# C matrices projected once with their taps added on VectorE, and the inputs' scaling and decaying moved

### Which function is being tuned?

```python
zxbcdt = u @ in_proj_w.T
z, xBC, dt = ...                    # 256, 768 and 8 columns
dt = softplus(dt + dt_bias)         # the second direction's flipped in time
xc = conv_general_dilated(xBC^T, conv_w, padding=3 before, one group a channel) + conv_b
x, BC = split(silu(xc^T))           # B and C: 128 channels for each direction

def ssd(x * dt, A * dt, B, C, chunk=128):
    Y_diag = einsum('bcln,bcsn,bhcls,bcshp->bclhp', C, B, Lmat, x)
    states = einsum('bcln,bhcl,bclhp->bchpn', B, decay_states, x)
    ...                             # states carried from chunk to chunk
    Y_off  = einsum('bcln,bchpn,bhcl->bclhp', C, states, exp(A_cs))
    return Y_diag + Y_off
```

### What does the change do?

The four blocks of x and B keep the folded convolution (FOLDED = 4). The two blocks of C are projected once, by three matmuls each, with plain weights that stand behind those of z. ScalarE takes the last tap with the bias out of the bank (mx_tap), VectorE adds the other three from shifted views of the bank, two blocks in turn (mx_taps, six instructions a sequence), and ScalarE puts SiLU on the result in place (mx_tapped). The gate projection takes the bank when the taps have been read.

xtm is gone. VectorE multiplies the turned x in the bank by dt, all chunks and both directions in four instructions of 128x512 a sequence (mx_inputs), into a buffer that holds a whole sequence. The product with the decay is made on GpSimd (mx_decayed), one or two units ahead. The preparation of the folded taps is made for four blocks.

```diff
 CONV_ORDER = [XA, XB, BF_, BB_, CF_, CB_]
+FOLDED = 4
+DIRECT = 6 - FOLDED
+TAPPED = (TAPS - 1) * DIRECT
+PLAIN = INNER + DIRECT * P
...
-        wc = sb("wc", [P, 2 * TAPS * CONV])
-        wc_hi, wc_lo = (wc[:, n * TAPS * CONV:(n + 1) * TAPS * CONV].rearrange("p (k n) -> p k n", k=TAPS).bitcast(F32R)
-                        for n in range(2))
-        wz_hi = sb("wz_hi", [P, INNER], F32R)
-        wz_lo = sb("wz_lo", [P, INNER], F32R)
+        wc = sb("wc", [P, 2 * TAPS * FOLDED * P])
+        wc_hi, wc_lo = (wc[:, n * TAPS * FOLDED * P:(n + 1) * TAPS * FOLDED * P].rearrange("p (k n) -> p k n", k=TAPS)
+                        .bitcast(F32R) for n in range(2))
+        wz_hi = sb("wz_hi", [P, PLAIN], F32R)
+        wz_lo = sb("wz_lo", [P, PLAIN], F32R)
+        w_plain = w_in[:, INNER:INNER + CONV].rearrange("p (g n) -> p g n", n=P)[:, CF_::CB_ - CF_, :]
+        tapc = sb("tapc", [P, DIRECT, TAPS])
...
-        xtm = [sb(f"xtm{q}", [P, NT, INNER]) for q in range(2)]
...
-        xdt = sb("xdt", [P, 2, INNER])
+        xdt = [sb(f"xdt{q}", [P, 2, NT, INNER]) for q in range(2)]
...
         rooms = {True: iter([front[:, q * NT * TOP * D:(q + 1) * NT * TOP * D] for q in range(2)]),
-                 False: iter([wc[:, q * NT * TOP * D:(q + 1) * NT * TOP * D] for q in range(6)])}
+                 False: iter([wc[:, q * NT * TOP * D:(q + 1) * NT * TOP * D] for q in range(FOLDED)]
+                             + [xdt[q][:, 0, :, :].rearrange("p c n -> p (c n)") for q in range(DIRECT)])}
         pair = [next(rooms[q in POOL_SUMS]).rearrange("p (t k w) -> p t k w", t=NT, k=TOP) for q in range(B)]
...
-        loads_w = [(w_in[:, 0:INNER + CONV + 2 * HEADS], w_inT), (taps, conv_w.partition_broadcast(P))]
+        loads_w = [(w_in[:, 0:INNER + CONV + 2 * HEADS], w_inT), (taps[:, :, 0:3 * P], conv_w[:, 0:3 * P].partition_broadcast(P)),
+                   (taps[:, :, 3 * P:], conv_w[:, BB_ * P:(BB_ + 1) * P].partition_broadcast(P))]
...
             for b in range(1, B):
                 load_x(b, ld_x)
+            with nc.allow_non_contiguous_dma(reason="a few taps, each to a partition of its own"):
+                for q, one in enumerate(CONV_ORDER[FOLDED:]):
+                    sp.dma_start(tapc[:, q, :], conv_w[:, one * P:(one + 1) * P].rearrange("k p -> p k")).then_inc(ld_k, 16)
...
             def mx_conv(n, j):
                 free = ((gm_r, 2 * n - 1), (gm_r, 2 * n), (sk_r, 2 * n + 1), (sk_r, 2 * n + 2),
-                        (tm_r, 4 * n + 1), (tm_r, 4 * n + 2), (cv_r, 8 * n + 5), (cv_r, 8 * n + 6))[j]
+                        (xdt_r, 4 * n + 2), (xdt_r, 4 * n + 4), (tap_v, TAPPED * (n + 1) - 1), (tap_v, TAPPED * (n + 1)))[j]
                 pe.wait_ge(*free)
                 ps = ring_ps[j % 2]
                 if j == 0:
                     pe.wait_ge(uh_r, n)
-                if j < 6:
+                if j < FOLDED:
                     cols = conv_cols(j)
                     if n == 1:
                         pe.wait_ge(taps_lo, j + 1)
                     hi, lo = ([w[:, k, cols] for k in range(TAPS)] for w in (wc_hi, wc_lo))
                     first = 0
                 else:
-                    cols = slice((j - 6) * P, (j - 5) * P)
+                    at = j - 6 if j >= 6 else CT + j - FOLDED
+                    cols = slice(at * P, (at + 1) * P)
                     if n == 1:
-                        pe.wait_ge(wz_r, 1)
+                        pe.wait_ge(wz_r, 2)
                     hi, lo = [wz_hi[:, cols]], [wz_lo[:, cols]]
                     first = TAPS - 1
...
-                pe.wait_ge(xdt_r, 8 * n + u + 1)
+                pe.wait_ge(xdt_r, 4 * n + 4)
                 pe.wait_ge(m_r, 8 * n + u + 1)
                 for h in range(HEADS):
                     ct, row = h // 2, h % 2 * HDIM
-                    mm = nc.tensor.matmul(y_ps[ct][row:row + HDIM, first:last], xdt[:, u % 2, h * HDIM:(h + 1) * HDIM],
+                    mm = nc.tensor.matmul(y_ps[ct][row:row + HDIM, first:last], xdt[n % 2][:, d, c, h * HDIM:(h + 1) * HDIM],
...
-            def mx_inputs(n, u):
-
-                d, c, _ = unit(u)
-                v.wait_ge(tm_r, 4 * n + 1 + c // 2)
+            def mx_inputs(n, k):
+
+                v.wait_ge(tm_mm, 4 * n + k + 1)
                 v.wait_ge(dt_v, 5 * n + 4)
-                v.wait_ge(yd_mm, 8 * n + u - 1)
-                v.wait_ge(xdd_r, 6 * n + min(u, STEPS - 2) - 1)
-                v.tensor_tensor(heads(xdt[:, u % 2, :]), heads(xtm[n % 2][:, c, :]),
-                                dt[n % 2][:, c, d * HEADS:(d + 1) * HEADS].unsqueeze(2).to_broadcast([P, HEADS, HDIM]),
-                                ALU.mult).then_inc(xdt_r, 1)
-
-            def mx_decayed(n, u):
-
-                d, c, _ = unit(u)
-                v.wait_ge(ea_r, n + 1)
-                v.wait_ge(xdt_r, 8 * n + u + 1)
-                v.wait_ge(st_mm, 6 * n + u - 1)
-                v.tensor_tensor(heads(xdd[:, u % 2, :]), heads(xdt[:, u % 2, :]),
-                                ea[n % 2][:, 4 + d, c, :].unsqueeze(2).to_broadcast([P, HEADS, HDIM]),
-                                ALU.mult).then_inc(xdd_r, 1)
+                v.wait_ge(yd_mm, 8 * (n - 1))
+                v.wait_ge(xdd_r, 6 * (n - 1))
+                for d in range(2):
+                    v.tensor_tensor(xdt[n % 2][:, d, 2 * k:2 * k + 2, :].rearrange("p c (h q) -> p c h q", h=HEADS),
+                                    ring_ps[k][:].rearrange("p (c h q) -> p c h q", c=2, h=HEADS),
+                                    dt[n % 2][:, 2 * k:2 * k + 2, d * HEADS:(d + 1) * HEADS].unsqueeze(3)
+                                    .to_broadcast([P, 2, HEADS, HDIM]), ALU.mult).then_inc(xdt_r, 1)
+
+            def mx_taps(n):
+
+                for k in range(1, TAPS):
+                    for q in range(DIRECT):
+                        v.wait_ge(*((tap_s, DIRECT * n + q + 1) if k == 1 else (tap_v, TAPPED * n + DIRECT * (k - 2) + q + 1)))
+                        rows = cm[n % 2][:, q, :]
+                        v.scalar_tensor_tensor(rows[:, k:S], ring_ps[q][:, 0:S - k], tapc[:, q, TAPS - 1 - k:TAPS - k],
+                                               rows[:, k:S], ALU.mult, ALU.add).then_inc(tap_v, 1)
...
-                def ahead(u):
-
-                    if not units:
-                        return
-                    mx_inputs(n, u)
-                    if u < STEPS - 2:
-                        mx_decayed(n, u)
...
-                    ahead(1)
...
-                    ahead(2)
...
-                ahead(3)
...
-                    ahead(4)
...
@@ -1047,21 +1047,23 @@
                     mx_neighbours(c, 0)
                     mx_neighbours(c, 1)
                     mx_rates(c)
+                    mx_inputs(c, 0)
+                    mx_inputs(c, 1)
                 if units:
                     mx_carried(n, 4)
                     mx_state(n, 4)
-                    ahead(5)
                     mx_decay(n, 5)
                 if l0:
                     l0_recur(l)
+                if conv:
+                    mx_taps(c)
                 if n == B - 1:
...
-                    ahead(6)
...
-                    ahead(7)
...
                 if conv:
-                    mx_inputs(c, 0)
-                    mx_decayed(c, 0)
                     mx_decay(c, 0)
...
                 if j == 2:
                     s.wait_ge(g_mm, 2 * n)
                     if n == 1:
-                        s.wait_ge(taps_lo, 6)
-                if j == 4:
-                    s.wait_ge(g_mm, 2 * n)
-                    s.wait_ge(yo_mm, 6 * (n - 1))
+                        s.wait_ge(taps_lo, FOLDED)
                 if j == 6:
                     s.wait_ge(yg_r, 2 * (n - 1))
                 ps = ring_ps[j % 2]
                 if j >= 6:
                     act(zs[n % 2][:, j - 6, :], ps[:], ACT.Silu).then_inc(cv_r, 1)
                     return
-                dst = (xs[:, j, 1:S + 1] if j < 2 else bm[:, j - 2, :] if j < 4 else cm[n % 2][:, j - 4, :])
+                dst = xs[:, j, 1:S + 1] if j < 2 else bm[:, j - 2, :]
                 act(dst, ps[:], ACT.Silu, bias=cb[:, CONV_ORDER[j]:CONV_ORDER[j] + 1]).then_inc(cv_r, 1)
+
+            def mx_tap(n, q):
+                s.wait_ge(cv_mm, 8 * n + FOLDED + q + 1)
+                s.wait_ge(g_mm, 2 * n)
+                s.wait_ge(yo_mm, 6 * (n - 1))
+                if n == 1:
+                    s.wait_ge(ld_k, 16 * DIRECT)
+                act(cm[n % 2][:, q, :], ring_ps[q][:], ACT.Identity, bias=cb[:, CONV_ORDER[FOLDED + q]:CONV_ORDER[FOLDED + q] + 1],
+                    scale=tapc[:, q, TAPS - 1:TAPS]).then_inc(tap_s, 1)
+
+            def mx_tapped(n, q):
+                s.wait_ge(tap_v, TAPPED * (n + 1) - DIRECT + q + 1)
+                act(cm[n % 2][:, q, :], cm[n % 2][:, q, :], ACT.Silu).then_inc(cv_r, 1)
             def mx_timemajor(n, k):
                 s.wait_ge(tm_mm, 4 * n + k + 1)
-                if k == 0:
```

(83 more changed lines are left out.)

### What does the profiler show before the change?

How to read it: one execution, slowest core, us unless ns; L and a number is a source line. 1 busy time by engine, 2 the same in 40 slices (tenths; PEclk the granted TensorE clock), 3 DMA queues, 4 the chain that set the end, 5 groups by cost and what they waited for, 6 DMA issues and landing times. The chain is left out here.

```text
span 749.9 us, 11960 instructions
## 1 busy us (share of the span) xinstructions
PE 616.2 (82%) x3241; PEld 426.6 (57%) x3242; DVE 475.2 (63%) x1218; ACT 374.9 (50%) x672; POOL 369.4 (49%) x469
## 2 busy tenths in 40 slices
PE   3029687999889989989998999999779799999920
PEld 1025464676666766656666666777546566666610
DVE  4845438767786875778687577786557344444447
ACT  3525575676376377547537654744411354554500
POOL 4732534730943563193266329436523076667734
PEclk9558899999999999999999999999989899999975
DMA  7200000000000000000000000400110032222246
GB/s 232 53 0 1 29 1 0 30 1 1 15 16 1 1 30 0 1 19 13 0 1 31 1 1 22 176 2 26 33 30 1 13 80 78 69 76 77 61 151 190
DMA packets 31680, 29.32 MB, mean 39 GB/s; under 512 B 6783, under 2 KB 28673, under 8 KB 31248
## 3 DMA queue, kind: packets, MB, share of 16 engines
q1 hardware_dynamic: 27024, 19.66, 9.0%
q0 software_dynamic: 4608, 9.07, 3.7%
HBM read 17.49 MB, written 11.75 MB: 39 GB/s over the span
## 5 line engine op out<-in xcount | busy, mean ns | idle before, releaser
L444 PE MATMUL bank<-uT_hi,wc 128*128 128x512 f32 x384 | 109.9, 431 | 13.8 <-ACT xtm L1423 9.5
L1644 POOL TENSOR_TENSOR seg<-adt,cst 128x512 f32<-128x512 f32 x64 | 67.6, 1062 | 87.6 <-PE bank L494 87.5
L444 PEld LDWEIGHTS bank<-uT_hi,wc 128*128 128x128 f32 x384 | 75.8, 203 | 36.8 <-ACT xtm L1423 10.9
L1752 POOL DMA_INDIRECT pairs<-zs,to_row x72 | 71.3, 991 | 29.3 <-issue 27.4
L494 PE MATMUL bank<-seg,cst 128*128 128x512 f32 x128 | 69.9, 629 | 12.3 <-POOL seg L1644 6.7
L1739 POOL DMA_INDIRECT slots<-xr,slot x64 | 69.2, 1081 | 17.4 <-issue 16.2
L1434 ACT ACTIVATE bank<-bank 128x512 f32<-128x512 f32 x64 | 37.5, 586 | 73.5 <-PE bank L494 73.2
L727 PE MATMUL bank<-work,xnT 128*128 x144 | 73.8, 595 | 0.0
L1210 DVE TENSOR_TENSOR xqr<-magic,bank 128x256 f32<-128x256 f32 x72 | 30.3, 421 | 62.7 <-ACT magic L1541 61.7
L934 DVE TENSOR_TENSOR mm_<-bank,gm 128x512 f32<-128x512 f32 x64 | 44.0, 687 | 39.9 <-ACT bank L1434 39.9
L1541 ACT ACTIVATE magic<-bank 128x256 f32<-128x256 f32 x72 | 27.6, 383 | 57.1 <-PE bank L727 57.1
(11 more groups left out here) (230 smaller groups left out, 1443.3 us busy)
## 6 DMA issues: line engine op xcount, KB each, us to landing
xe<-slots SPq DMA_DIRECT2D x72, 66.0 KB, 1.8
wc<-pairs SPq DMA_DIRECT2D x6, 512.0 KB, 6.9
x_all<-in_x SPq DMA_DIRECT2D x8, 256.0 KB, 5.5
work<-in_w SPq DMA_DIRECT2D x1, 2048.0 KB, 7.8
out<-x_all SPq DMA_DIRECT2D x8, 256.0 KB, 2.6
front<-in_conv_w SPq DMA_DIRECT2D x1, 1536.0 KB, 8.4
pairs<-zs,to_row POOLq DMA_INDIRECT x72, 2.3
slots<-xr,slot POOLq DMA_INDIRECT x64, 2.4
```

Source lines behind the costliest of these rows:

```text
L444: mm = nc.tensor.matmul(ps[:], one, u[:, first + k:first + k + S], start=(part == 0 and k == 0), stop=(part == 2 and k == len(w) - 1))
L1644: g.tensor_tensor(seg[:, u % 2, :, :], adt[n % 2][:, c, d * HEADS:(d + 1) * HEADS].unsqueeze(2).to_broadcast([P, HEADS, P]), cst[:, (UPTO, ...
L1752: g.indirect_dma_start(pairs_d, bass.IndirectOffsetOnAxis(ap=to_row[:, n, :], axis=0), ye[:, n, :], None, bounds_check=B * S * TOP - 1, oo ...
```

### How long did it take before?

| what | value |
|---|---|
| median of three runs | 752.19 us (751.41 to 752.25) |
| profiled execution, its own time | 752.09 us |
| its span | 749.9 us |
| PE (TensorE) busy | 616.2 us, 82% of the span |
| DVE (VectorE) busy | 475.2 us, 63% |
| ACT (ScalarE) busy | 374.9 us, 50% |
| POOL (GpSimd) busy | 369.4 us, 49% |
| mean granted TensorE clock | 0.919 of full speed |

### Did it help?

The edit cost 2.1% of the run time.

| | before | after |
|---|---|---|
| median | 752.22 us | 769.9 us (766.46 to 771.56) |
| ratio | | 1.0207, 95% interval 1.0174 to 1.024 |
| span of the profiled execution | 749.9 us | 766.9 us (its own time 768.76 us) |
| PE busy, instructions | 616.2 us, 3241 | 618.1 us, 3082 |
| DVE busy | 475.2 us | 479.0 us |

The change made the kernel slower by about 2% (the ratio is the one on record; the two medians divide to 1.0235). TensorE is as long busy as before although it has 159 instructions fewer, at a mean granted clock of 0.862 instead of 0.919. Where the span grew by 17.0 us is read by marks. The first matmul of the skip product (xs with wfd) comes once in each round; the eight of before start at 68.40, 120.94, 185.35, ..., 444.28 and 503.05 us, those of after at 64.27, 114.53, 181.85, ..., 451.54 and 513.48 us, and the last output projection starts at 588.63 and 604.16 us.

A forecast was written before the change was run, and what follows sets the result against it. TensorE was taken to set the pace in the seven steady rounds; 5 to 6 us from these and another 3 us from the round without units and tap preparation gave 752 - 9 = 743 us, 8 in 10 between 727 and 758.

The forecast's parts named there:

- The 18 matmuls saved: C projection on TensorE: 18 of 24 matmuls leave each round, 4.7 us a round, 38 us at most, mostly lost in waiting.
- The length of the new queue: VectorE, masked decay to last tap: almost no gap, last tap at about 351.3 us, 1.6 us after the old gate projection start.
- The gain ahead of it: Before the third wait: scaling and decaying leave VectorE, softplus starts about 2.35 us earlier, waits of 2.0 and 1.2 us mostly go.
- Both terms together: Full round: softplus about 2.35 us earlier, gate projection 1.6 us later; net gain about 0.8 us a round.
- 5 to 6 us of gain: Seven steady rounds: net gain of about 0.8 us each, together 5 to 6 us.
- The start and the end: Outside the seven rounds: the round without units and the shorter preparation of the taps give another 3 us.
- The prediction's way to the other side: VectorE's taps slow or colliding with GpSimd's products, waits over 4 us, clock falls: 1 us more a round, 759 us; slower 0.25.

The follow-up runs named there:

- the C matrices' half alone: Against the kernel before, only C's part changed: C projected once, taps on VectorE, inputs copied, scaled and decayed as before; 765.7 us, ratio 1.0155.
- the inputs' half alone: Against the kernel before, only the inputs' part changed: scaled by VectorE from the banks, decayed on GpSimd, six blocks folded; 776.3 us, ratio 1.0276.

### Why the time went up and not down

**The main cause.** The change takes work from TensorE and gives it to VectorE in the one stretch of the round in which TensorE depends on VectorE's queue: the middle, between the fifth masked decay of the units and the gate projection, where both engines use the same two PSUM banks. This queue was 11.0 us long and ended 2.8 us ahead of TensorE's need; now it is 17.0 us long, and TensorE waits for it. The 6 us are: 2.4 us for the four products of the inputs, 3.9 us for the six taps, 1.9 us for an instruction held by GpSimd (2.57 us instead of 0.68 us), less 2.3 us for one scaling and one decaying that left. The number that shows it: with TensorE kept busy by matmuls of zeros through the wait, leaving out four of the six taps, 2.6 us a round, took the median from 768.6 to 745.9 us, the profiled span from 769.5 to 748.5 us and the full round from 67.3 to 64.9 us, at nearly the same granted clock (0.94 and 0.95). The full round before was 64.7 us, with the change 67.4 us. Part of the loss goes through TensorE's clock, which falls behind the new waits; that share was not separated.

**The 18 matmuls saved.** Forecast as 38 us at most, and mostly lost. They are gone from the timeline (24 matmuls took 5.7 us, six at full clock take 1.5 us, so the most is 4.2 us a round, where the forecast had 4.7 us), and nearly all of their time is wait now: the C projection's first matmul waited 4.78 us for VectorE's products in five of the seven rounds that have both units and this projection, where the wait was 0.95 us. The direction of this step was right, the size of the loss was too small.

**The length of the new queue.** This is the term that failed. The prediction put the last tap at about 351.3 us, 15.4 us behind the end of the masked decay; it came 17.0 us behind it. Products (2.4 us) and taps (3.9 us, forecast 4.2 us) were sized right. What was left out is that VectorE would be held: the scaling that left the queue had itself been held for 1.5 us (1.87 us for an instruction of 0.42 us), and the prediction booked its removal as a gain. The holding doesn't leave with the instruction. It goes to the next one of VectorE's with both inputs in SBUF that meets GpSimd's products. With four scatters on GpSimd moved in front of these products the gate log was back at 0.68 us, an instruction of the recurrence took 2.46 us instead of 0.68 us, and the time stayed (768.5 us).

**The gain ahead of it.** Forecast: the chain of softplus starts 2.35 us earlier, and the waits of 2.0 and 1.2 us mostly go. In the round shown the first wait fell from 2.04 to 0.40 us, the second stayed at 1.19 us, and ScalarE's chain started 1.6 us earlier, counted from the projection of the B matrices. The 2.35 us had the same fault as the queue: they were 1.26 and 1.09 us for two instructions that take 0.42 and 0.43 us when nothing holds them. When they left, the instructions behind them ran beside GpSimd's work instead: the subtraction in front of softplus took 1.41 us instead of 0.69 us and the limit behind it 0.72 us instead of 0.43 us, while the maximum ahead of both fell from 2.03 to 1.68 us, which makes 0.7 us more.

**Both terms together.** The forecast of 0.8 us gained a round was 2.35 us for the gain ahead less 1.6 us for the later gate projection. Over four rounds, from one projection of the B matrices to the next, the measured means are: 13.7 before and 11.8 us now up to the end of the masked decay, a gain of 1.9 us; 13.8 and 17.3 us from there to the gate projection, a loss of 3.5 us; 37.66 and 38.34 us from there to the next projection of B, a loss of 0.7 us, which had been put at nothing, and of which 0.5 us is a wait for GpSimd's segment mask in two of the four rounds. That makes 2.3 us lost a round instead of 0.8 us gained. From the first to the eighth mark the kernel lost 14.6 us where the forecast had 5 to 6 us of gain; that is some 20 of the 27 us between 743 and 769.9 us. Of the 3.5 us, 2.6 us remained when zeros kept the clock up; the other 0.9 us are slow matmuls that reach the gate projection later than the tap that it needs.

**The start and the end.** The start gave 4.1 us (forecast: about 3 us for the start and the round without units). The last rounds, forecast as neutral, cost 5.1 us from the eighth mark to the last output projection. TensorE's waits there grew by 1.9 us only (12.9 to 14.8 us); its busy time grew by 3.1 us although it ran fewer instructions, at a granted clock of 0.82 instead of 0.94. The kernel with the inputs' products first in the queue has the same decaying on GpSimd and took 84.0 us for this stretch at a clock of 0.94, less than the 85.6 us before the change; the kernel with the zeros took 94.0 us at 0.83. So the moved decaying does not explain the loss, and the clock goes with it. Why the clock was lower there in one kernel and not in the other is open.

**The clock.** The prediction's way to the other side had the clock fall behind a wait of over 4 us, and give 759 us. It did fall: 0.63 of full speed from 340 to 354 us, with the wait and the slow matmuls behind it, and 0.862 on average instead of 0.919. Holding it through the middle with zeros gave nothing back (768.6 us): TensorE then waited at the gate projection, and in most rounds the clock fell behind that. So filling the wait is no way to get the time back, but the clock's share in the loss was not measured by itself, as no run held it through the whole round. In two kernels the slow matmuls lay on the path: with the C matrices' half alone the wait comes last (2.57 us for the taps), and the 2.8 us of slow matmuls behind it lengthen the round; with the inputs' half alone the 24 matmuls behind the wait take 7.5 us instead of 5.7 us, and VectorE waits for TensorE afterwards.

**Each half.** The taps alone made 765.7 us, the inputs alone 776.3 us, both 769.9 us. The losses don't add: both halves lengthen the same queue (11.0 us before, 15.0 us with the taps alone, 13.1 us with the inputs alone, 17.0 us with both), and the saved matmuls only pay behind the wait that the inputs make.

### What carries over to other kernels?

Before work is moved to an engine with spare time on average, walk its queue in order through the stretch where the busiest engine needs something from it: here VectorE was 63% busy over the span, and had 2.8 us to spare where 6 us were added. A wait says where a queue is late, not how much is to be had there: filling it with other work, or ending it earlier by a new order of the same queue, brought nothing (768.6 and 773.9 us against 769.9 us), and shortening the queue by 2.6 us gave 2.4 us a round. After filling a wait, look where the wait and the lower clock went. An instruction that is long because another engine holds it doesn't take the holding along when it leaves.

### What did the runs show of the hardware?

VectorE instructions with two inputs in SBUF were held through a whole row of GpSimd products, not through one. After the change, GpSimd's timeline beside the gate log of 2.57 us:

```profile
336.65 0.63 POOL L1668 TENSOR_TENSOR stt_<-state,ea 128x256 f32<-128x256 f32 x1
337.22 0.62 POOL L1679 TENSOR_TENSOR xdd<-xdt,ea 128x256 f32<-128x256 f32 x1
337.79 1.04 POOL L1653 TENSOR_TENSOR seg<-adt,cst 128x512 f32<-128x512 f32 x1
```

The log started at 336.82, when the first product was under way, and ended at 339.39, 0.56 us after the third; alone it takes 0.68 us. In the kernel with the scatters in front it was the same for an instruction of the recurrence from 344.20 to 346.66 us, 0.55 us after GpSimd's last product. The indirect scatters held nothing of the kind: in the kernel before, the same gate log ran during one, in 0.68 us.

The Trainium skill, "SBUF — State Buffer", section "Who interferes with whom", says that a VectorE instruction with two SBUF inputs contends with a GpSimd instruction that reads SBUF, and, in its section "SBUF: two separate sides", that whichever of the two starts first keeps the shared ports for the whole instruction. The traces agree on who is held (2.57 us instead of 0.68 us); that the hold lasts through three GpSimd instructions in a row is what the rows add.

A wait of 4.78 us of TensorE was followed by matmuls of 512 columns at 0.43 us instead of 0.23 us for about 9 us. Twenty bf16 matmuls of zeros in its place (4.48 us) kept them at 0.23 us there. In one full round a wait of 2.18 us at the gate projection was followed by matmuls at 0.43 us from the fifth on, in another, behind the same wait, they stayed at 0.23 us.
